# A new order of the units of work on all four engines, and new counts of zero products

## What was changed

The places of the units in the programs of all four engines are laid out anew, and so are the counts of zero products: ahead of the pairs of scores there were 15 and are now 28, in the four parts of the layers there were 44 (8, 7, 16 and 13) and are now 38 (7, 9, 12 and 10); one more beside pair 0 and 11 at the start stay. Every unit has the same instructions, banks and waits. Below is the core of the diff; the other entries of the tables move by a few places in the same way.

```diff
-ZEROS_IN_PAIR = [1, 0, 0, 0, 0, 0, 2, 2, 0, 0, 0, 2, 0, 1, 0, 0, 0, 0, 0, 0, 1, 0, 2, 1, 1, 2, 0, 0, 0, 0, 0, 0]
-ZEROS_IN_LAYER = [[0, 1, 0, 1, 0, 1, 3, 2], [0, 3, 2, 1, 0, 0, 1, 0], [0, 1, 3, 2, 3, 1, 3, 3], [2, 1, 1, 2, 0, 1, 3, 3]]
+ZEROS_IN_PAIR = [2, 0, 3, 0, 1, 1, 3, 3, 0, 0, 2, 0, 0, 0, 0, 0, 0, 0, 1, 0, 0, 1, 1, 2, 3, 0, 0, 1, 3, 1, 0, 0]
+ZEROS_IN_LAYER = [[2, 0, 3, 0, 0, 0, 0, 2], [2, 0, 2, 3, 1, 0, 1, 0], [1, 0, 3, 2, 1, 1, 2, 2], [2, 0, 0, 1, 1, 3, 3, 0]]
...
POOL_AT = {
...
-    "turn": [3, 4, 5, 6, 7, 8, 9, 13, 25],
-    "weights0": [10, 11, 12, 14, 15, 16, 18, 19, 21, 23, 24, 26, 28, 29, 33, 35],
+    "turn": [3, 4, 5, 6, 7, 8, 9, 12, 20],
+    "weights0": [10, 11, 13, 14, 15, 16, 18, 19, 22, 24, 25, 26, 29, 31, 33, 36],
-    "hid": [[30, 31, 32, 34, 36, 37, 38, 39, 40, 41, 42, 43, 44, 45, 46, 47, 49, 50, 52, 53, 54, 55, 57,
-        58], [59, 60, 61, 62, 64, 65, 67, 68, 70, 71, 73, 74, 76, 77, 78, 79, 83, 84, 85, 86, 88, 89, 90,
+    "hid": [[30, 32, 34, 35, 37, 38, 39, 40, 41, 42, 43, 44, 45, 46, 47, 48, 50, 51, 53, 54, 56, 57, 58,
+        59], [60, 61, 62, 63, 65, 66, 68, 69, 70, 71, 72, 73, 75, 76, 78, 79, 83, 84, 85, 86, 88, 89, 90,
         91]],
-    "rope": [51, 56, 63, 69],
+    "rope": [27, 49, 55, 77],
...
ACT_AT = {
...
-    "wqk": [0, 5],
+    "wqk": [0, 1],
-    "exp0": [21, 22, 23, 24, 26, 27, 31, 32, 35, 36, 37, 39, 40, 43, 44, 46, 48, 49, 51, 52, 55, 56, 58, 59,
-        62, 65, 66, 67, 71, 75, 76, 79],
-    "pt": [25, 28, 30, 34, 38, 42, 45, 50, 53, 57, 60, 63, 68, 74, 80, 82],
+    "exp0": [21, 22, 23, 24, 26, 27, 31, 32, 35, 36, 37, 38, 40, 43, 44, 45, 49, 50, 51, 54, 55, 56, 58, 59,
+        61, 63, 66, 67, 68, 72, 79, 80],
+    "pt": [25, 28, 30, 34, 39, 42, 46, 48, 53, 57, 60, 64, 69, 74, 78, 83],
-    "gelu": [[157], [191], [203], [217]],
+    "gelu": [[157], [191], [215], [217]],
...
PE_AT = {
...
-    "scores0": [20, 21, 22, 26, 27, 28, 30, 34, 38, 39, 40, 43, 44, 46, 50, 51, 54, 55, 58, 60, 63, 65, 68,
-        69, 72, 73, 76, 81, 83, 91, 92, 95],
+    "scores0": [20, 21, 24, 26, 27, 29, 31, 33, 34, 38, 39, 42, 44, 47, 50, 51, 56, 57, 58, 61, 62, 65, 67,
+        68, 73, 75, 78, 79, 83, 84, 88, 94],
-    "turned0": [29, 31, 33, 41, 45, 49, 53, 57, 62, 66, 70, 75, 82, 86, 97, 102],
-    "values0": [32, 36, 37, 48, 52, 56, 61, 64, 71, 74, 77, 84, 90, 96, 105, 106],
+    "turned0": [28, 30, 32, 40, 43, 49, 53, 55, 63, 69, 72, 74, 81, 87, 93, 101],
+    "values0": [35, 36, 45, 48, 52, 54, 60, 64, 71, 76, 77, 85, 92, 98, 106, 107],
-    "turn_back": [80],
-    "made": [[88, 89, 93, 94, 100, 103, 104, 108, 111, 113, 115, 118, 120, 123, 126, 127, 130, 131, 134,
-        135, 138, 139, 144, 145], [147, 149, 152, 153, 156, 157, 160, 161, 164, 165, 170, 172, 176, 177,
-        180, 182, 187, 188, 193, 196, 200, 206, 207, 209]],
-    "down": [[98, 99, 101, 107, 109, 112, 114, 116, 117, 119, 121, 124, 128, 129, 132, 133, 136, 137, 141,
-        142, 146, 148, 150, 151], [154, 155, 158, 159, 162, 163, 167, 168, 174, 175, 178, 179, 184, 185,
-        191, 197, 199, 201, 202, 211, 212, 215, 217, 218]],
+    "turn_back": [70],
+    "made": [[90, 91, 95, 96, 100, 103, 105, 108, 112, 113, 115, 118, 119, 121, 122, 126, 129, 130, 134,
+        135, 138, 139, 142, 145], [147, 149, 152, 153, 156, 157, 160, 161, 165, 167, 170, 172, 176, 178,
+        179, 182, 190, 191, 194, 196, 199, 206, 209, 210]],
+    "down": [[97, 99, 102, 104, 109, 111, 114, 116, 117, 120, 123, 124, 127, 128, 131, 132, 136, 137, 141,
+        144, 146, 148, 150, 151], [154, 155, 158, 159, 163, 164, 168, 169, 174, 175, 177, 181, 184, 185,
+        187, 197, 203, 204, 207, 212, 213, 215, 217, 218]],
-    "zeros_q": [[194, 198, 213, 205], [251, 255, 259, 257], [265, 269, 274, 272], [320, 321, 325, 327]],
-    "zeros_f": [[232, 243, 246, 247], [281, 296, 297, 302], [314, 315, 316, 336], [341, 342, 345, 346]],
+    "zeros_q": [[200, 195, 202, 198], [261, 248, 260, 252], [276, 269, 275, 270], [322, 323, 326, 327]],
+    "zeros_f": [[231, 233, 239, 247], [282, 292, 294, 293], [310, 311, 317, 318], [340, 343, 344, 346]],
...
DVE_AT = {
...
-    "silu": [[69, 70, 74, 75, 76, 77, 78, 81, 83, 85, 87, 89, 91, 92, 95, 96, 98, 99, 100, 102, 104, 105,
-        108, 109], [111, 112, 115, 116, 119, 120, 122, 123, 125, 127, 130, 131, 133, 135, 138, 139, 143,
-        144, 147, 150, 151, 154, 156, 158]],
+    "silu": [[70, 71, 74, 75, 76, 78, 80, 81, 83, 85, 87, 88, 90, 92, 95, 96, 97, 98, 100, 102, 104, 105,
+        108, 109], [111, 113, 115, 117, 119, 120, 123, 124, 127, 128, 130, 131, 133, 135, 138, 139, 144,
+        145, 147, 150, 152, 153, 155, 159]],
-    "max": [[157, 160, 165, 166], [193, 195, 199, 200], [211, 214, 216, 219], [239, 240, 243, 244]],
-    "sums": [[161, 164, 168, 169], [196, 198, 203, 204], [213, 218, 220, 224], [241, 242, 245, 248]],
+    "max": [[158, 160, 164, 166], [193, 195, 199, 200], [211, 214, 216, 220], [239, 240, 243, 244]],
+    "sums": [[161, 165, 168, 169], [196, 198, 203, 205], [213, 218, 219, 224], [241, 242, 245, 247]],
-    "mlp": [[183], [222], [247], [255]],
+    "mlp": [[183], [222], [251], [256]],
...
```

More of the change, by code:

```diff
@@ L79 @@
 POOL_AT = {
-    "deviation0": [0, 1],
-    "scale0": [2],
-    "turn": [3, 4, 5, 6, 7, 8, 9, 13, 25],
-    "weights0": [10, 11, 12, 14, 15, 16, 18, 19, 21, 23, 24, 26, 28, 29, 33, 35],
+    "deviation0": [0, 2],
+    "scale0": [1],
+    "turn": [3, 4, 5, 6, 7, 8, 9, 12, 20],
+    "weights0": [10, 11, 13, 14, 15, 16, 18, 19, 22, 24, 25, 26, 29, 31, 33, 36],
     "resid": [17],
-    "gate_rem": [20],
-    "zeros": [22],
-    "deviation1": [[27], [48]],
-    "hid": [[30, 31, 32, 34, 36, 37, 38, 39, 40, 41, 42, 43, 44, 45, 46, 47, 49, 50, 52, 53, 54, 55, 57,
-        58], [59, 60, 61, 62, 64, 65, 67, 68, 70, 71, 73, 74, 76, 77, 78, 79, 83, 84, 85, 86, 88, 89, 90,
-        91]],
@@ L91 @@
-    "rope": [51, 56, 63, 69],
[L92 to L98, removed]
+    "gate_rem": [21],
+    "zeros": [23],
+    "deviation1": [[28], [52]],
+    "hid": [[30, 32, 34, 35, 37, 38, 39, 40, 41, 42, 43, 44, 45, 46, 47, 48, 50, 51, 53, 54, 56, 57, 58,
+        59], [60, 61, 62, 63, 65, 66, 68, 69, 70, 71, 72, 73, 75, 76, 78, 79, 83, 84, 85, 86, 88, 89, 90,
+        91]],
@@ L99 @@
+    "rope": [27, 49, 55, 77],
+    "s_dev": [[64], [93]],
+    "skip": [[67], [97]],
+    "y_dev": [[74], [98]],
+    "rot": [[80, 81, 82, 87], [100, 101, 103, 104], [105, 106, 107, 112], [119, 120, 122, 123]],
+    "weights": [[92, 94, 95, 96], [108, 109, 110, 111], [113, 115, 117, 118], [124, 125, 126, 127]],
+    "f_dev": [[99], [114], [121], [130]],
+    "bias": [[102], [116], [128], [129]],
 }
 ACT_AT = {
-    "wqk": [0, 5],
-    "xt0": [1, 7],
-    "low": [2, 3, 4, 6, 8, 9, 10, 11, 12, 13, 14, 15, 16, 17, 18, 19],
+    "wqk": [0, 1],
@@ L104 @@
+    "xt0": [2, 8],
+    "low": [3, 4, 5, 6, 7, 9, 10, 11, 12, 13, 14, 15, 16, 17, 18, 19],
     "rqt": [20],
[3 rows of a table removed]
[3 rows of a table added]
     "lat_exp": [29],
     "lat_t": [33],
-    "loc": [[41], [54], [70], [85]],
+    "loc": [[41], [52], [71], [86]],
     "lat_ot": [47],
[L112 to L125, removed]
@@ L126 @@
-    "f_cols": [[156], [189], [200], [216]],
-    "gelu": [[157], [191], [203], [217]],
+    "gate": [[62], [92]],
+    "mixed": [[65], [95]],
+    "xt": [[70], [103]],
+    "tanh": [[73, 76, 77, 81, 82, 84, 85, 87, 88, 89, 90, 91, 93, 94, 96, 97, 98, 99, 100, 101, 102, 104,
+        105, 106], [108, 109, 110, 111, 112, 113, 114, 116, 117, 118, 119, 120, 121, 122, 124, 125, 130,
+        131, 132, 135, 137, 138, 141, 143]],
+    "exp8": [[75], [107]],
+    "s_cols": [[115], [149]],
+    "h_cols": [[123], [153], [160], [194]],
@@ new lines @@
+    "square": [[126, 127, 128, 129], [154, 155, 158, 159], [161, 162, 169, 172], [196, 197, 198, 200]],
+    "v_rows": [[133, 134], [163, 164], [170, 171], [199, 201]],
+    "turned": [[136, 139, 140, 142], [165, 166, 167, 168], [179, 180, 183, 184], [203, 204, 205, 206]],
+    "exp": [[144, 145, 147, 148], [173, 174, 176, 177], [185, 186, 187, 193], [207, 208, 210, 212]],
+    "ptw": [[146, 150, 151, 152], [175, 178, 181, 182], [188, 190, 192, 195], [209, 211, 213, 214]],
+    "f_cols": [[156], [189], [202], [216]],
@@ L128 @@
+    "gelu": [[157], [191], [215], [217]],
 }
 PE_AT = {
-    "xt0": [0, 6],
-    "qk0": [1, 2, 3, 4, 7, 8, 9, 11, 12, 13, 14, 15, 16, 17, 18, 19],
-    "v0": [5, 10],
-    "scores0": [20, 21, 22, 26, 27, 28, 30, 34, 38, 39, 40, 43, 44, 46, 50, 51, 54, 55, 58, 60, 63, 65, 68,
-        69, 72, 73, 76, 81, 83, 91, 92, 95],
-    "lat_rows": [23],
-    "rq": [24],
-    "lat_scores": [25],
-    "turned0": [29, 31, 33, 41, 45, 49, 53, 57, 62, 66, 70, 75, 82, 86, 97, 102],
-    "values0": [32, 36, 37, 48, 52, 56, 61, 64, 71, 74, 77, 84, 90, 96, 105, 106],
@@ L140 @@
-    "lat_t": [35],
-    "lat_out": [42],
-    "lat_back": [47],
-    "remote": [59],
-    "loc_back": [[67], [110]],
-    "mixed": [[78], [122]],
-    "proj": [[79], [125]],
-    "turn_back": [80],
-    "xt": [[85], [140]],
```

(105 more changed lines are left out.)

## What the kernel has to compute

```python
# One decoder body on x of 8 x 512 x 128 fp32: layernorm, then a sublayer, added to x, four times
x = x + attention(layernorm(x))     # 16 heads of 8, causal band of 128 keys; beside it 4 latent heads over
                                    # 64 pooled rows; a gate mixes the two, then out_w
x = x + experts(layernorm(x))       # 8 experts of width 352, silu(g) * u, top 2 of a softmax router
x = x + state_space(layernorm(x))   # B_w (64 x 128), unit-circle eigenvalues, C_w, skip path D
x = x + layers(layernorm(x))        # 2 layers, each:

def _layer(x, wqkv, qs, ksc, wo, lg, lb, w1, b1, w2, b2):
    b, n, _ = x.shape
    h = shift_token(x)
    q, k, v = jnp.split(h @ wqkv, 3, axis=-1)            # 8 heads of 64
    ...
    q, k = rotary_xpos(l2norm(q) * qs, l2norm(k) * ksc)
    o = local_attention(q, k, v)                         # windows of 64, own and previous
    x = x + o @ wo
    h = shift_token(x)
    ...
    h = (h - mu) / jnp.sqrt(var + 1e-05) * lg + lb
    a, g = jnp.split(h @ w1 + b1, 2, axis=-1)
    return x + (a * jax.nn.gelu(g, approximate=False)) @ w2 + b2
```

## Baseline

| | before |
|---|---|
| time, median of 2 runs | 300.81 us (300.44 to 301.18) |
| profiled execution, its own time | 299.6 us |
| its span on the slowest core (core 1) | 297.8 us |
| spans of the 8 cores | 288.7 to 297.8 us |
| PE busy | 261.5 us (88%) |
| DVE busy | 201.8 us (68%) |
| ACT busy | 156.7 us (53%) |
| POOL busy | 150.2 us (50%) |
| zero products on PE | 71, 25.1 us busy |
| chain that ended last | its last pieces lie in part 3's gelu, w2 and final add |

### Profiler output for the unedited kernel

One profiled execution on the slowest core, in us unless ns is written; L12 is line 12 of the kernel. 1 busy time (PEld: TensorE's weight loads), 2 busy tenths in 40 slices (PEclk: granted clock), 3 DMA queues, 4 the chain that ended last, 5 costly groups with the idle time before them and its releaser, 6 DMA issues. The chain is left out here.

```text
span 297.8 us, 5278 instructions; the slowest of 8 cores (288.7 to 297.8 us)
## 1 busy us (share of the span) xinstructions
PE 261.5 (88%) x1743; PEld 189.5 (64%) x1743; DVE 201.8 (68%) x617; ACT 156.7 (53%) x448; POOL 150.2 (50%) x243
## 2 busy tenths in 40 slices
PE   7878899989999999999978988888689998868774
PEld 2646466646778898888556965454468775337553
DVE  2898864574664967866898646799995636974432
ACT  2656557433375445443545660845565783396423
POOL 3899675746246568597535462421523514412230
PEclk9996575575599999999999999899989999999999
DMA  7999700000000000000010000003010000030001
GB/s 146 328 333 346 241 0 2 0 2 0 0 3 1 2 0 1 2 0 2 1 28 9 2 0 2 1 0 70 2 36 2 1 2 0 1 70 3 0 3 35
DMA packets 3516, 12.52 MB, mean 42 GB/s; under 512 B 416, under 2 KB 1696, under 8 KB 2848
## 3 DMA queue, kind: packets, MB, share of 16 engines
q1 hardware_dynamic: 3200, 11.83, 13.3%
q10 hardware_dynamic: 288, 0.34, 0.5%
HBM read 10.33 MB, written 0.26 MB: 36 GB/s over the span
## 5 line engine op out<-in xcount | busy, mean ns | idle before, releaser
L679 POOL TENSOR_TENSOR low<-low,wqk 128x256 f32<-128x256 f32 (+1 forms) x48 | 34.5, 728 | 25.0 <-PE ps L1129 13.2
L708 POOL TENSOR_TENSOR qr<-rope_a,rope_b 128x512 f32<-128x512 f32 x16 | 20.9, 1306 | 32.7 <-DVE ss L1832 32.7
L838 ACT ACTIVATE low<-ps 128x256 f32<-128x256 f32 (+1 forms) x48 | 18.4, 384 | 28.5 <-PE ps L1117 20.5
L1634 DVE SCALAR_TENSOR_TENSOR low<-low,ps 128x256 f32<-128x256 f32 (+1 forms) x48 | 19.7, 416 | 18.3 <-ACT wqk L839 17.9
L1116 PE MATMUL ps<-xt,gate_w 128*128 128x256 f32 (+1 forms) x96 | 30.1, 396 | 2.0 <-DVE low L1634 1.9
L715 POOL TENSOR_TENSOR rings<-rings,wmax 128x512 f32<-128x512 f32 x16 | 16.8, 1051 | 27.6 <-DVE wmax L1865 27.6
L601 POOL TENSOR_TENSOR rings<-rings,pack_attention 128x512 f32<-128x512 f32 x16 | 20.3, 1268 | 19.6 <-ACT rings L803 19.2
L1117 PE MATMUL ps<-xt,up_w 128*128 128x256 f32 (+1 forms) x96 | 29.0, 384 | 0.0
L1006 PE MATMUL ps<-any_col,zero_row 128*128 128x512 bf16 x71 | 25.1, 458 | 3.6 <-POOL any_col L574 2.2
L1129 PEld LDWEIGHTS ps<-down_w,low 128*128 128x128 f32 (+1 forms) x192 | 25.8, 191 | 2.6 <-issue 1.0
L794 ACT ACTIVATE rings<-ps,maxes 128x128 f32<-128x128 f32 x64 | 19.7, 369 | 13.6 <-DVE maxes L1512 13.4
(11 more groups left out here) (255 smaller groups left out, 613.9 us busy)
## 6 DMA issues: line engine op xcount, KB each, us to landing
pack_layer<-in_layer SPq DMA_DIRECT2D x2, 1557.0 KB, 28.5
down_w<-in_down_w SPq DMA_DIRECT2D x1, 1536.0 KB, 19.7
vte<-vt SPq DMA_DIRECT2D x12, 128.0 KB, 2.4
gate_w<-in_gate_w SPq DMA_DIRECT2D x1, 1408.0 KB, 12.3
up_w<-in_up_w SPq DMA_DIRECT2D x1, 1408.0 KB, 15.9
pack_rear<-in_rear SPq DMA_DIRECT2D x1, 840.0 KB, 21.9
pack_attention<-in_attention SPq DMA_DIRECT2D x1, 690.0 KB, 8.1
qr<-in_rope SPq DMA_DIRECT2D x1, 512.0 KB, 22.8
```

Of the source, the lines that this page charges most:

```text
L679: G.tensor_tensor(hid[0:n, k % 2, :], sil[0:n, k % 2, :], up[0:n, k % 2, :], ALU.mult).then_inc(m_hid, 1)
L708: G.tensor_tensor(qr[:, u, :], rope_a[u % 2][:], rope_b[u % 2][:], ALU.add).then_inc(d["rot"], 1)
L838: A.activation(sil[0:n, k % 2, :], ps[0:n, k % 2, 0:TH], ACT.Tanh, scale=0.5)
L1634: V.scalar_tensor_tensor(sil[0:n, k % 2, :], sil[0:n, k % 2, :], 1.0, ps[0:n, k % 2, 0:TH], ALU.add, ALU.mult).then_inc(m_silu, 1)
```

## Timing with the edit

The kernel now needs 0.67% more time.

The changed kernel took 299.55 us (median of 22 runs, 297.71 to 311.33); the kernel before, run beside it, took 298.24 us (21 runs). The ratio is 1.0067, with a 95% interval of 1.0039 to 1.0096: a small loss, where 296.8 us, a gain of 1.3%, was forecast. The time lies inside the range given, but on the other side of no change. Every ratio here compares the fast executions of the two kernels alone, without those in which one die ran slower at a lower clock or that took over 1.5% more than the kernel's fastest, so it need not be the quotient of two medians.

A forecast was written before the change was run, and what follows sets the result against it. The slowest core, held in the attention by TensorE at half clock, was taken to set the time: 300.8 - 7.5 (clock regained) + 3.5 (net cost of zero products) = 296.8 us, range 289 to 303.5 us.

The forecast's parts named there:

- the attention of the slowest core is held by TensorE at half clock: Front's attention, 45 to 50 and 55 to 60 us: PE always busy at clock 0.50, DVE only 1.70 to 2.19 of 5 us.
- the slowest core regains 11 us of clock, 7.5 us of span: Slowest core: clock rises from 0.902 to about 0.94, regaining some 11 us of clock and so about 7.5 us of span.
- The start of the sum, 300.8 us: Time of the kernel before, 300.8 us, from which the forecast's gain was subtracted and to which its cost was added.
- a us of lost clock costs 0.68 us of span: Cores 1 and 0, same program: 29.2 against 15.9 us of clock lost, 9.1 us longer, so 0.68 us of span per us.
- the moved units: Units given new places: counted as nothing, as no wait is removed and engines behind the attention do the same work.
- the 13 added products: Zero products added in the attention: 7.3 us at 558 ns each, 5.0 at full clock; counted as 4.5 to 6 us.
- the six taken out of the layers: Zero products removed from the layers: give back at most 6 x 0.381 = 2.3 us.
- The way to a loss that the prediction named: Clock stays down in attention or fails in layers: about 308 us; chance 0.09 for slower by over 2%.

## Afterwards

### Why the prediction was wrong

The main cause of the measured outcome: the 13 zero products that were added to the attention gave back about 5 us of lost clock on each core and cost as much time as that was worth, so that nothing was left of the expected gain. (Clock lost is (1 - granted clock) x span.) With their counts alone put into the kernel before, and no unit moved, the clock lost fell from 20.4 to 15.4 us for the mean core, its span went from 292.6 to 293.0 us, and the time was 1.0055 of before (1.0005 to 1.0105); the whole change came to 1.0067 (1.0039 to 1.0096). That the remaining small loss is the products' own isn't shown: over all executions the medians with their counts alone and before are level, 298.34 and 298.45 us.

In the changed kernel the harm sits in the first third of the attention. With the order and the counts of that third put back, and 6 of the 13 products left behind it, the mean span was 289.8 us, 2.8 us under the kernel before, with 14.6 us of clock lost against 20.4: most of the gain that was forecast, though the time hardly shows it (0.998 of before, 0.991 to 1.0051).

Point by point:

- **That the attention of the slowest core is held by TensorE at half clock: right for the core that was read, and not for the others.** That core's PE was busy all the time at 0.50 from 45 to 50 and from 55 to 60 us. But it was the only one of the eight under 0.7 from 40 to 50 us, and at 55 to 60 us, where the clock of core 0 is 0.56 too, DVE is busy 4.90 of 5 us there and PE 3.66: clock given back at such a place brings little.
- **That the slowest core regains 11 us of clock, 7.5 us of span: the step that failed.** It took the one profiled core with 0.902 for what the slowest core usually has. Over 22 executions of the kernel before, the slowest core's median clock was 0.913 and the change's was 0.934; by clock lost 25.7 against 19.6 us, 6 us and not 11. The mean core regained 3 to 5 us (18.2 to 20.4 us lost before, in three sets of executions, and 15.1 after). The start of the sum, 300.8 us, was in the same way the median of two executions; over 21 it is 298.24 us.
- **That a us of lost clock costs 0.68 us of span: mis-sized, and not a constant.** It came from two cores. Straight lines through span and clock lost of all cores give 0.48 to 0.60 us in the kernel before and 0.81 after the change. So the 5 us that the mean core regained are worth 2.4 to 3 us at before's price, and the 6 us of the slowest core 2.9 to 3.6 us, not 7.5. Why what is left is dearer now was not taken apart; it goes with half clock at 40 to 50 us, where PE is busy all the time (see the moved units below).
- **That the 13 added products cost 4.5 to 6 us, and the six taken out of the layers give back up to 2.3: the first was put too high, the second was not measured by itself.** Read at the same 15 us of clock lost, the core is 2.8 us longer with the new counts ahead of the pairs of scores in the old order (292.8 against 290.0 us), and 2.3 us shorter when the change gets the old counts ahead of the pairs back (290.5 against 292.8). Nearly all of it belongs to the 7 products of the first third: with these alone taken out of the change it is 290.4 us, and the other 6 cost nothing by that measure: with them ahead of the later pairs the clock lost is 16.8 us and the mean span 291.7 us, without them 20.0 and 293.8 us.
- **That the moved units count for nothing: wrong in the first third of the attention.** There the new order puts TensorE at half clock from 40 to 50 us, on 7 of 8 cores against 1 before, where PE is busy all the time. With this third and its counts put back the mean span of the changed kernel fell from 292.9 to 289.8 us; with the counts alone put back it fell to 291.7 us, so the order of that third is worth some 1.9 us and its 7 added products some 1.2 us (a rough split: the kernel before itself had mean spans of 291.8 to 292.9 us in three sets of executions). The mirror, the kernel before with the new third, was slower (1.0147; 1.0029 to 1.0266), though its ratio rests on two executions; over all of them the medians are 300.40 against 298.45 us.
- **That every unit keeps its waits, as was said of the change: not so for the zero products of the layers.** Such a unit waits only where its count isn't zero. The new order with all old counts took 307.45 us, 1.0251 of before, and that isn't the price of the order alone: on each of its eight cores TensorE stands still for 3.6 us before three zero products that the new counts leave out at that place. With the new counts of the layers the mean span is 293.8 in place of 301.3 us.

The sum with what was measured: the mean core gains 2.4 to 3 us through the clock and is 2.7 us longer at equal clock lost (292.8 against 290.1 us), and its span is 292.9 us against 291.8 to 292.9 us in the three sets of executions of the kernel before.

The way to a loss that the prediction named, half clock staying in the attention although the products run, is half of what happened: half clock left 65 to 75 us, where PE is busy all the time (mean clock of the eight cores 0.50 and 0.51 before, 0.94 and 0.86 after), and came to 40 to 50 us, where PE is busy all the time too. Seen on single instructions: the 16 products of 16 columns at L1199 ran at full clock in the kernel before and at half clock after, on core 0 as on two others of the eight (durations in ns, least, median and most, and the first and last start). Before:

```profile
L1199 PE MATMUL ps<-rv_bd,vt x16: 262/263/263, 36.9 to 38.5; 128*128 128x16 f32 x16
```

After:

```profile
L1199 PE MATMUL ps<-rv_bd,vt x16: 234/374/374, 38.8 to 41.9; 128*128 128x16 f32 x16
```

They take 3.4 us in place of 1.9 us, DVE waits 3.0 us for them, and POOL is busy only 1.02 of the 5 us that follow 40 us on that core, against 3.22.

What made the clock fall at that place isn't settled. On core 0 after the change PE was busy only 2.99 of the 5 us from 30 to 35 us, and stood still for 1.76 us before the transposes at L1191, which waited for ACT; the clock fell behind it, to 0.63 from 35 to 40 us and 0.50 then. By the Trainium skill, page "TensorE: Matmul & The Clock Gate", section "HAM oscillation — how this bites in real kernels", a kernel whose PE waited for DMA between groups of matmuls fell back to the lower clock at each wait. On this core a wait does stand before the fall. But waits don't tell the cores apart: in the same trace PE stood still for the same 0.69 and 0.31 us on cores 4 and 6, and from 40 to 50 us core 4 ran at 1.00 and core 6 at 0.50. And with the new order and the old counts PE shows no such gap on core 0 (5.00 and 4.75 of 5 us busy from 30 to 40 us), and the clock was still 0.67 from 40 to 45 and 0.50 from 45 to 50 us. Which of the moved units does it was not tried one by one.

### What to carry to other kernels

Filler work that keeps TensorE's clock up is worth only what the clock brings at that very place, and here 6 such products behind the first third of the attention paid while 7 inside it did not: look first whether PE or another engine sets the pace there, and price the clock over many cores and executions, not from the worst core of one profile. A reordering that looks neutral can bring a stretch of half clock to a place where TensorE sets the pace, so compare the granted clock stage by stage on all cores, not its mean. Where fixed orders on several engines are matched to each other, putting back one engine's order alone makes a new wait (here TensorE stood still for 4.5 us at one place) and measures that instead. The same holds for a table of counts whose entries carry waits (here 3.6 us).

### What the runs showed of the hardware

- Half clock doesn't double an instruction's time. The zero product of 512 bf16 columns took 381 ns at full clock and 634 ns at most, 1.66 times; the fp32 product of 16 columns 263 and 374 ns, 1.42 times. The Trainium skill, page "TensorE: Matmul & The Clock Gate", section "Single matmul latency", gives for one bf16 matmul of N columns (398 + N) / 2.4 ns at the upper and (219 + N) / 1.2 ns at the lower level: 379 and 609 ns for 512 columns. The trace agrees at full clock and lies 4% above at half.
- The clock of the same program differs from core to core and from run to run: in one execution of the changed kernel it was 0.930 to 0.976, and the spans 287.1 to 297.2 us. With eight cores that compute the same, the time is that of the unluckiest, and a mean span 2.8 us shorter (289.8 against 292.6 us) moved the time by only 0.2%, which its interval doesn't tell from nothing.
